# Twelve buffers for an expert step's rows, powers between half couples of scatters, and an end in eight chunks on two queues

**Profile.** One profiled execution on the slowest core, in us unless ns is written; L12 is line 12 of the kernel. 1 busy time (PEld: TensorE's weight loads), 2 busy tenths in 40 slices (PEclk: granted clock), 3 DMA queues, 4 the chain that ended last, 5 costly groups with the idle time before them and its releaser, 6 DMA issues. The chain is left out here.

```text
span 450.9 us, 8512 instructions
## 1 busy us (share of the span) xinstructions
PE 359.0 (80%) x2739; PEld 193.0 (43%) x2739; DVE 272.1 (60%) x559; ACT 183.2 (41%) x409; POOL 162.1 (36%) x171
## 2 busy tenths in 40 slices
PE   1689999999999999999998478935507788788760
PEld 0543353433534435344341257735504455465540
DVE  3478977689777798787789656835402232233212
ACT  2683655646556565465630045430012233233220
POOL 2264223234222442224300120457652445445450
PEclk9978999999999999999999979965555555555555
DMA  8769998988978588395880000000023433343315
GB/s 257 312 145 214 287 223 260 302 218 204 221 176 216 128 191 218 76 223 129 195 228 0 1 0 2 9 19 25 24 66 74 94 87 94 91 98 82 94 33 140
DMA packets 55091, 61.50 MB, mean 136 GB/s; under 512 B 22900, under 2 KB 35244, under 8 KB 54928
## 3 DMA queue, kind: packets, MB, share of 16 engines
q1 hardware_dynamic: 45760, 54.30, 47.8%
q10 hardware_dynamic: 6768, 4.62, 3.9%
q0 software_dynamic: 2528, 2.14, 1.6%
HBM read 11.95 MB, written 11.83 MB: 53 GB/s over the span
## 5 line engine op out<-in xcount | busy, mean ns | idle before, releaser
L684 DVE TENSOR_TENSOR prod<-ps_t,a_rep 128x1024 f32<-128x1024 f32 x128 | 152.1, 1219 | 35.4 <-PE ps_t L384 29.3
L791 POOL TENSOR_TENSOR a<-a,mask 128x512 f32<-128x512 f32 (+1 forms) x40 | 46.8, 1171 | 84.3 <-ACT a L544 82.1
L384 PE MATMUL ps_t<-b,vt 32*128 32x512 f32 x512 | 74.7, 650 | 2.0 <-DVE prod L684 1.9
L404 PE MATMUL ps_d<-prod,keep 128*32 128x512 f32 x512 | 69.1, 611 | 1.2 <-DVE prod L684 0.9
L1254 POOL DMA_INDIRECT parts<-y_sb,x_in x47 | 46.0, 978 | 59.0 <-ACT y_sb L1353 42.9
L325 PEld LDWEIGHTS ps_m<-om_r,sel 128*128 128x128 f32 x193 | 29.0, 188 | 75.3 <-ACT mask L522 28.2
L325 PE MATMUL ps_m<-om_r,sel 128*128 128x256 f32 x193 | 49.3, 334 | 0.0
L1500 PE MATMUL ps_xv<-attention_pack,x_in 128*128 128x128 f32 x47 | 21.0, 446 | 31.5 <-DMA x_in<-rows 31.5
L1140 DVE COPY xs<-ps_xv 128x128 f32<-128x128 f32 x47 | 13.7, 291 | 45.7 <-PE ps_xv L1500 45.7
L768 POOL TENSOR_TENSOR om_r<-om_f,om_r 56x512 fp32r<-56x512 f32 x16 | 20.3, 1272 | 56.7 <-ACT om_r L511 56.6
L1345 ACT ACTIVATE gated<-ps_s 128x128 f32<-128x128 f32 x47 | 13.0, 278 | 62.2 <-PE ps_p L1509 62.2
(11 more groups left out here) (151 smaller groups left out, 494.3 us busy)
## 6 DMA issues: line engine op xcount, KB each, us to landing
a_rep<-a SPq DMA_DIRECT2D x128, 256.0 KB, 4.8
rows<-blank SPq DMA_DIRECT2D x8, 1056.0 KB, 7.4
w_in<-in_experts ACTq DMA_DIRECT2D x47, 96.0 KB, 2.0
a_rep<-a SPq DMA_DIRECT2D x32, 128.0 KB, 3.6
x_in<-rows SPq DMA_DIRECT2D x47, 33.0 KB, 1.9
x_in<-rows SPq DMA_DIRECT2D x47, 32.0 KB, 1.8
start<-in_start SPq DMA_DIRECT2D x1, 1344.0 KB, 7.8
both<-parts SPq DMA_DIRECT2D x4, 256.0 KB, 4.0
```

Source lines behind the costliest of these rows:

```text
L384: mm = pe.matmul(out, vt[par][r, v % 2, :, :, :].rearrange("p j y c -> p (j y c)"), b[par][r, pair_taps(v // 2), :].rearrange("p t x -> p ...
L404: mm = pe.matmul(ps_d[r, :], fold[:, v % 2, :], p, start=v == 0, stop=False, skip_group_check=True)
L684: dve.tensor_tensor(p[:, :, :], t[:, :, :], a_rep[par][:, ms, pair_taps(v // 2), :].rearrange("p m t x -> p m (t x)"), ALU.mult).then_inc( ...
L791: pool.tensor_tensor(v, v, mask[(PAIRS * par + k) % 2][:, 0:wide, :], ALU.mult).then_inc(a_done, 1)
```

**Starting point.**

| what | value |
|---|---|
| median of 3 runs | 452.91 us (451.58 to 456.62) |
| profiled execution's own time | 452.74 us |
| its span in the profile | 450.9 us |
| busy in the span: TensorE | 359.0 us (80%) |
| VectorE | 272.1 us (60%) |
| ScalarE | 183.2 us (41%) |
| GpSimd | 162.1 us (36%) |
| DMA queue of SyncE and ScalarE (q1) | 45,760 packets, 54.30 MB, 47.8% of 16 engines |
| DMA queue of GpSimd's scatters (q0) | 2,528 packets, 2.14 MB, 1.6% of 16 engines |
| costliest on the chain that ended last | DMA `parts` 7%, DMA `x_in` 5%, GpSimd `rows` 3% |

**Computes.**

```python
t = t + attention(_ln_t(t))
n = _ln_t(t)                                  # (v - mean) / sqrt(var + eps)
logits = n @ gate_w + gate_b
probs = softmax(logits)
top_probs, top_idx = top_k(probs, 2)
top_probs = top_probs / sum(top_probs)
for each token and each of its two experts e:
    hidden = silu(n @ w1[e]) * (n @ w2[e])    # 64 -> 128
    t = t + share * (hidden @ w3[e])          # 128 -> 64
```

**Change tried.** The rows, their indices and the results of an expert step get twelve buffers instead of six; the weights keep six, under a constant of their own. `place` is split into two halves of four scatters, and the powers of the layer norm for couples 2 and 3 are put between the halves of couples 0 and 1. The readback, the sums and the stores at the end work on eight chunks of two tiles instead of four of four; SyncE's queue has the even chunks and ScalarE's the odd ones.

```diff
--- before.py
+++ after.py
@@ -820,8 +820,10 @@
 
 
     K = 2 * TPI
-    RING = 6
+    RING, WRING = 12, 6
     LOADS = 4
+    CHUNKS = 2 * COUPLES
+    HALF = K // 2
     LN_STEPS = 2 * K + 1
     GATE_STEPS = 2 * K + 3
 
@@ -884,13 +886,13 @@
         table = sb("table", [2, P], I32)
 
         x_in = [sb(f"x_in{b}", [P, C + ROW]) for b in range(RING)]
-        w_in = [sb(f"w_in{b}", [P, HIDDEN + C]) for b in range(RING)]
+        w_in = [sb(f"w_in{b}", [P, HIDDEN + C]) for b in range(WRING)]
         xs = [sb(f"xs{b}", [P, P]) for b in two]
         gated = [sb(f"gated{b}", [P, P]) for b in two]
         hidden = [sb(f"hidden{b}", [P, P]) for b in two]
         y_sb = [sb(f"y_sb{b}", [P, C]) for b in range(RING)]
-        both = [sb(f"both{b}", [P, K, 2, C]) for b in range(COUPLES)]
-        added = [sb(f"added{b}", [P, K, C]) for b in range(COUPLES)]
+        both = [sb(f"both{b}", [P, HALF, 2, C]) for b in range(CHUNKS)]
+        added = [sb(f"added{b}", [P, HALF, C]) for b in range(CHUNKS)]
 
         bank_xv, bank_s, bank_p, bank_go = ps("ps_xv"), ps("ps_s"), ps("ps_p"), ps("ps_go")
         ps_x = [bank_xv[:, 0, 0:PIX], bank_go[:, 0, 0:PIX]]
@@ -947,7 +949,7 @@
         tab_ps = sem("tab_ps")
         tab_done = sem("tab_done")
         x_here = [sem(f"x_here{b}") for b in range(RING)]
-        w_here = [sem(f"w_here{b}") for b in range(RING)]
+        w_here = [sem(f"w_here{b}") for b in range(WRING)]
         sent = [sem(f"sent{b}") for b in range(RING)]
         xt_ps = sem("xt_ps")
         xs_done = sem("xs_done")
@@ -956,7 +958,7 @@
         hidden_done = sem("hidden_done")
         y_ps = sem("y_ps")
         y_done = sem("y_done")
-        both_in = [sem(f"both_in{b}") for b in range(COUPLES)]
+        both_in = [sem(f"both_in{b}") for b in range(CHUNKS)]
         sum_done = sem("sum_done")
         finished = sem("finished")
         stored = sem("stored")
@@ -993,12 +995,13 @@
                 sp.dma_start(x_in[b][:, C:C + ROW], rows[bass.ds(row, P), :]).then_inc(x_here[b], 16)
             for b in range(RING):
                 sp.wait_ge(sent[b], 16 * ((STEPS - 1 - b) // RING + 1))
-            for q in range(COUPLES):
-                sp.dma_start(both[q][:, :, :, :], parts_view[:, K * q:K * (q + 1), :, :]).then_inc(both_in[q], 16)
-            for q in range(COUPLES):
-                sp.wait_ge(finished, q + 1)
-                sp.dma_start(out_view[:, K * q:K * (q + 1), :], t_tok[:, K * q:K * (q + 1), :]).then_inc(stored, 16)
-            sp.wait_ge(stored, 16 * COUPLES)
+            for c in range(0, CHUNKS, 2):
+                sp.dma_start(both[c][:, :, :, :], parts_view[:, HALF * c:HALF * (c + 1), :, :]).then_inc(both_in[c], 16)
+            for c in range(0, CHUNKS, 2):
+                sp.wait_ge(finished, c + 1)
+                sp.dma_start(out_view[:, HALF * c:HALF * (c + 1), :], t_tok[:, HALF * c:HALF * (c + 1), :])\
+                  .then_inc(stored, 16)
+            sp.wait_ge(stored, 16 * CHUNKS)
 
         @block.vector
         def _(dve):
@@ -1149,7 +1152,7 @@
                 dve.wait_ge(both_in[q], 16)
                 dve.tensor_tensor(added[q][:, :, :], both[q][:, :, 0, :], both[q][:, :, 1, :], ALU.add).then_inc(sum_done, 1)
                 dve.wait_ge(sum_done, q + 1)
-                tokens = t_tok[:, K * q:K * (q + 1), :]
+                tokens = t_tok[:, HALF * q:HALF * (q + 1), :]
                 dve.tensor_tensor(tokens, added[q][:, :, :], tokens, ALU.add).then_inc(finished, 1)
 
             def ln(s, q):
@@ -1217,8 +1220,8 @@
                     keep_x(s + 2)
                 if s + 1 < STEPS:
                     hide(s + 1)
-            for q in range(COUPLES):
-                finish(q)
+            for c in range(CHUNKS):
+                finish(c)
 
         @block.gpsimd
         def _(pool):
@@ -1234,13 +1237,13 @@
                 pool.tensor_tensor(rstd[s][:, q, :], var_eps[s][:, q, :], minus_half[:, :], ALU.pow)\
                     .then_inc(ln_pow[s], 1)
 
-            def place(q):
+            def place(q, half):
 
                 pool.wait_ge(staged, 2 * (q + 1))
                 pool.wait_ge(blank_in, 16 * BLANKS)
                 pool.wait_ge(slot_done, q + 1)
                 pool.wait_ge(share_done, q + 1)
-                for k in range(K * q, K * (q + 1)):
+                for k in range(K * q + HALF * half, K * q + HALF * (half + 1)):
                     for w in two:
                         pool.indirect_dma_start(
                             out=rows[:, :], out_offset=bass.IndirectOffsetOnAxis(ap=slot_at[:, k, w:w + 1], axis=0),
@@ -1261,12 +1264,15 @@
                 power(0, q)
             power(1, 0)
             power(1, 1)
-            place(0)
+            place(0, 0)
             power(1, 2)
-            place(1)
+            place(0, 1)
+            place(1, 0)
             power(1, 3)
-            place(2)
-            place(3)
+            place(1, 1)
+            for q in (2, 3):
+                for half in two:
+                    place(q, half)
             last_part = pool.snap(2 * TT * P - 1)
             for s in range(STEPS):
                 send(s)
@@ -1329,13 +1335,13 @@
 
             def weights_in(s):
 
-                b = s % RING
+                b = s % WRING
                 if s == 0:
                     act.wait_ge(tab_done, 1)
                 if s % LOADS == 0:
                     expert_rows.extend(table_values(act, 1, s, (EXPERTS - 1) * P))
-                if positive(s - RING + 1):
-                    act.wait_ge(y_ps, s - RING + 1)
+                if positive(s - WRING + 1):
+                    act.wait_ge(y_ps, s - WRING + 1)
                 act.dma_start(w_in[b][:, :], w_rows[bass.ds(expert_rows[s], P), :]).then_inc(w_here[b], 16)
 
             def silu(s):
@@ -1393,15 +1399,23 @@
             turned(1, 3)
             keep(3)
             gap_exps(3)
-            for s in range(RING - 1):
+            for s in range(WRING - 1):
                 weights_in(s)
             silu(0)
             for s in range(STEPS):
                 if s + 1 < STEPS:
                     silu(s + 1)
                 shared(s)
-                if s + RING - 1 < STEPS:
-                    weights_in(s + RING - 1)
+                if s + WRING - 1 < STEPS:
+                    weights_in(s + WRING - 1)
+            for b in range(RING):
+                act.wait_ge(sent[b], 16 * ((STEPS - 1 - b) // RING + 1))
+            for c in range(1, CHUNKS, 2):
+                act.dma_start(both[c][:, :, :, :], parts_view[:, HALF * c:HALF * (c + 1), :, :]).then_inc(both_in[c], 16)
+            for c in range(1, CHUNKS, 2):
+                act.wait_ge(finished, c + 1)
+                act.dma_start(out_view[:, HALF * c:HALF * (c + 1), :], t_tok[:, HALF * c:HALF * (c + 1), :])\
+                   .then_inc(stored, 16)
 
         @block.tensor
         def _(pe):
@@ -1500,9 +1514,9 @@
                 pe.transpose(ps_xt[s % 2], x_in[b][:, 0:2 * C], ident).then_inc(xt_ps, 1)
 
             def products(s):
-                b = s % RING
+                b = s % WRING
                 pe.wait_ge(xs_done, s + 1)
-                pe.wait_ge(w_here[b], 16 * uses(s))
+                pe.wait_ge(w_here[b], 16 * (s // WRING + 1))
                 if positive(s - 1):
                     pe.wait_ge(hidden_done, s - 1)
                 pe.matmul(ps_h1[s % 2], w_in[b][0:C, 0:HIDDEN], xs[s % 2][0:C, :], start=True, stop=True)
```

**Predicted.** The prediction took the round trip of the ring of six buffers to bound the expert steps. Its terms: 452.9 - 22.7 (rings) - 1.0 (end), with 0 for the powers, = 429.2 us; predicted 429 us, range 417 to 434.

**Outcome.** The edit saved 6.0% of the run time.

The changed kernel takes 426.52 us (median; 425.51 to 428.84) against 452.46 us before: ratio 0.9402, with an interval of 0.9356 to 0.9447. It is 25.9 us faster.

What follows compares the result with a forecast made beforehand.

Steps and rivals of the forecast that it cites:

- the ring of rows: Expert steps: the six-buffer round trip, about 8.2 us every four steps, bounds them; twelve buffers open it, 22.7 us less.
- TensorE bounds the loop now: Expert steps with twelve buffers: TensorE sets 1.56 us a step at clock 0.50, 46 x 1.56 = 71.8 us.
- six buffers of weights: Expert steps: the weights keep six buffers and are early enough; no time counted.
- the circle has slack with twelve buffers: Expert steps: ten steps of slack, 15.6 us at the burst's pace, against some 8 us of round trip.
- I count 0, within 1 us: Powers moved into GpSimd's scatters: removing the last couple's 1.51 us wait is offset by waiting for the power's input.
- 1 us less: End of the kernel: loads begin a little sooner from two queues, sums behind the last landing half as long; 1 us less.
- The other case: Expert steps: steadier work raises TensorE's clock, GpSimd's scatter limits at 1.28 us, up to 35.6 us saved; chance 0.25.
- The strongest case for slower: Expert steps: crowded DMA engines push a send over 2.05 us, GpSimd waits before powers; about 458 us, slower 0.02.

**Why the prediction was right, and where it was not.**

The forecast was 429 us with a range of 417 to 434 us; 426.52 us were measured, 25.9 us less than before against 23.7 us foreseen.

- **The main cause is the ring of rows, as predicted.** With six buffers the rows of a step could be loaded only when the send of six steps before had landed, and since TensorE turns rows two steps ahead, that round trip of a send (2.66 us to land), a load (1.89 us) and the steps' own work came round every four steps. It held the 47 steps at 2.05 us each, 94.5 us in all. With twelve buffers of rows and results put alone into the kernel before, first to last send took 71.24 us, as in the whole change, and the time was 430.9 us, ratio 0.951 (0.9465 to 0.9554). The prediction had 71.8 us for it and was 0.6 us off. The Trainium skill, "DMA: Bandwidth & Descriptors", section "Anatomy of one DMA — SWDGE (gpsimd) path", gives a DMA from GpSimd a fixed cost of about 2.0 us whatever its size. The trace is near it and somewhat above: a send of 32 KB took 2.66 us to land.
- **TensorE bounds the loop now, as predicted.** It is busy 30.00 of 30.00 us at a granted clock of 0.50, so that six buffers of weights were indeed enough. With each transposition made twice the sends moved from 1.56 to 1.77 us apart.
- **That the circle has slack with twelve buffers was right, but the price of a trip was taken as a constant.** The prediction set ten steps of slack, 15.6 us, against some 8 us of round trip. With seven buffers, five steps to go round, a mean trip of 8.2 us would have cost 75.6 us; 80.54 us were measured, because trips vary (one on the chain took 9.60 us against 7.8 us for five steps) and only the long ones count. Eight buffers took 74.14 us with two late sends, and twelve had none. In the time, 428.13 us and ratio 0.9392 (0.9336 to 0.9448), eight cannot be told from twelve.
- **The step that failed: "I count 0, within 1 us" for the moved powers.** The reason given was that GpSimd, which raises the layer norm's variances to a power between its scatters of rows, "then waits for the power's input in the middle of a couple". That wait is only 0.18 us. In the kernel before the variances were written at 293.49 us and the power ran at 298.46 us, held up by four scatters; VectorE's next shares came late by that, and GpSimd idled 3.04 us for them at the second couple and 1.51 us at the fourth. Only the 1.51 us had been counted. With the powers alone moved, first to last scatter fell from 45.60 to 41.65 us and the ratio of the times was 0.992 (0.989 to 0.995), about 3.6 us.
- **"1 us less" at the end, for sums half as long behind the last landing, failed too.** With the eight chunks alone the ratio was 1.0025 (0.9998 to 1.0052). The sums behind the last wait took 2.20 us in the changed kernel and 1.67 us before: half of the data landed together as before, and a half-size sum takes 0.29 us against 0.42 us.
- **The other case, in which steadier work brings TensorE's clock up and GpSimd's sends bound the loop (chance 0.25), did not come.** The granted clock stayed at 0.50 through all steps, with TensorE busy without a gap. What a higher clock would give was right: with 70 idle products on TensorE ahead of the steps and two in each of them the clock was 1.00 throughout in one profiled execution, GpSimd's 1.28 us a send bounded the loop as foreseen, first to last send took 59.03 us, and the kernel 413.87 us. In another profiled execution the clock fell about 45 us after the first send, and in two of eight executions the kernel took 425.31 and 430.68 us. The Trainium skill, "TensorE: Matmul & The Clock Gate", part 1, says that the throttled clock is the default and that activity releases the throttle. The traces agree in that the clock was at 0.50 before the added products and at 1.00 behind them, but being "busy" in the profile's sense was not enough here.
- **The strongest case for slower did not come either.** It was that loads far ahead and denser sends crowd the DMA engines. The DMA engines' share did rise, from 0.39 to 0.55, and rows took up to 4.6 us to land, but ten steps of 1.56 us cover this.

By the two profiles the changed stages give up 27.4 us (3.88 for the scatters, 23.24 for the loop, 0.30 for the end): the forecast had 3.9 us too little for the scatters, 0.5 too little for the loop and up to 1 too much for the end, so that a part of the misses cancelled out in the 429 us. The medians' 25.9 us lie between this and the 23.9 us of the two spans; the difference, 3.5 us, is in the stage ahead of the first scatter, which the change leaves alone and which moves from profile to profile.

**What to carry to other kernels.**

Count a ring's distance in steps as the waits have it, not by its buffers (an engine that works two steps ahead takes two away), and cover the longest trip that the trace shows, not the mean. In an in-order queue compare the time at which an input was written with the time at which its short instruction ran: behind a batch of long ones it costs its consumer the whole batch, and this shows as idle time elsewhere. When a loop has become TensorE's, look at the granted clock first: here it was worth 12.2 us of the loop (71.24 against 59.03 us, where it held), about half of what the rings brought, while with the old ring of six the same added products brought nothing (97.30 against 94.48 us).

**What the runs showed of the hardware that was not expected.**

- TensorE busy for 30.00 of 30.00 us, with small fp32 products, at a granted clock of 0.50 throughout. With 70 idle bf16 products ahead of the steps the clock was 1.00 at their start. With nothing added in the steps it was down 5 us after the first send (347.17 us; the stretch from 352 us), with one idle product of 256 columns in a step it fell about 18 us after the first send (343.61 us; the stretch from 360 us), and with two it stayed through all 47 steps in one profiled execution and fell about 45 us after the first send in another (343.00 us; the stretch from 388 us). Without the 70 ahead, two a step left it at 0.50 in the profiled execution.
- At 0.50 the first idle product of 256 columns cost a step 0.03 us (1.56 to 1.59 us) and two cost 0.25 us (1.81 us). Why the first was nearly free wasn't tried.
- With six buffers, whose stalls leave TensorE busy 1.81 of 4 us, the same products lost the clock, and first to last send took 97.30 us: more than the 94.48 us without them.
- Loads of the rows (32 and 33 KB) took 1.7 to 4.6 us to land in the changed kernel, 2.7 at the median (those of 345 to 415 us), and 1.6 to 3.6 us, 2.2 at the median, in the kernel before (345 to 436 us). With eight buffers one on the chain took 3.96 us.
